# Depthwise convolutions with one of four rounds of blocks computed on VectorE

### What does this kernel compute?

```python
def _dw_sep_conv(x, dw, pw):
    y = conv_general_dilated(x, dw, (1, 1), 'SAME', dimension_numbers=('NCHW', 'OIHW', 'NCHW'),
                             feature_group_count=x.shape[1])
    return einsum('bchw,oc->bohw', y, pw)

h = _batchnorm(x, bn1_g, bn1_b)
qkv = _dw_sep_conv(h, qkv_dw, qkv_pw)
q, k, v = split(qkv, 3, axis=1)
...                                        # k, v resized to 16x16; norms; attn = (q k + bias) * SCALE; o = attn v
o = _dw_sep_conv(o, out_dw, out_pw)
out = o + x
...                                        # batch norm, relu, 1x1 product, residual
```

### What was edited?

A convolution has three rounds on TensorE (`ROUNDS`). The fourth slice of four blocks is computed by VectorE in two pairs, a product and eight multiply-adds with a scalar per channel, in two accumulators (`side`). ScalarE moves blocks 3, 2 and 1 from there to Z with the channels turned in pieces of 32 or 64 partitions; block 0 is written straight to Z. ScalarE evicts all of rounds 0 and 1 and blocks 0 and 1 of round 2, VectorE blocks 2 and 3 of round 2.

```diff
+ROUNDS = CHUNKS - 1
+SIDE = (3, 2, 1, 0)
+Z_ACT, Z_DVE = 4 * ROUNDS - 2 + 3, 3
...
+        side = shared[:, 0:2 * TB].rearrange("p (a n) -> p a n", a=2)
...
+        def taken_by_dve(q, a):
+            return q == ROUNDS - 1 and a >= 2
...
 # ScalarE
                 def take_conv(n):
 
-                    for q in range(CHUNKS):
-                        for a in range(2):
-                            k, half, i, part = combo(q, a)
-                            act.wait_ge(conv_done, convs(n, q, a))
-                            act.activation(Z[:, k, i * TB:(i + 1) * TB], part, ACT.Copy).then_inc(z_by_act, 1)
+                    for q in range(ROUNDS):
+                        if q == ROUNDS - 1:
+                            for x, a in enumerate(SIDE[:3]):
+                                move_side(n, x, a)
+                        for a in range(4):
+                            k, half, i, part = combo(n, q, a)
+                            if not taken_by_dve(q, a):
+                                act.wait_ge(conv_done, convs(n, q, a))
+                                act.activation(Z[:, k, i * TB:(i + 1) * TB], part, ACT.Copy).then_inc(z_by_act, 1)
+
+                def move_side(n, x, a):
+                    k, i = a % KT, a // KT * CHUNKS + CHUNKS - 1
+                    act.wait_ge(side_ready, n * 3 + x + 1)
+                    rows = 2 * QR if a == 2 else QR
+                    for src in range(0, P, rows):
+                        to = (src + a * QR) % P
+                        last = act.activation(Z[to:to + rows, k, i * TB:(i + 1) * TB], side[src:src + rows, x % 2, :], ACT.Copy)
+                        if src + rows < P:
+                            last.then_inc(side_moved, 1)
+                        else:
+                            last.then_inc(z_by_act, 1)
...
 # VectorE
                 def take_conv(n):
 
-                    for q in range(CHUNKS):
-                        for a in range(2, 4):
-                            k, half, i, part = combo(q, a)
+                    side_blocks(n)
+                    q = ROUNDS - 1
+                    for a in range(4):
+                        if taken_by_dve(q, a):
+                            k, half, i, part = combo(n, q, a)
                             dve.wait_ge(conv_done, convs(n, q, a))
                             dve.tensor_copy(Z[:, k, i * TB:(i + 1) * TB], part).then_inc(z_by_dve, 1)
 
+                def side_blocks(n):
+
+                    b, name = n // 2, ("dw1", "dw2")[n % 2]
+                    if n % 2 == 0:
+                        dve.wait_ge(border_ready, 4)
+                        dve.wait_ge(h_by_act, (b + 1) * NTB)
+                        dve.wait_ge(h_by_dve, (b + 1) * NTB)
+                    else:
+                        dve.wait_ge(o_placed, (b + 1) * NTB * KT + KT)
+                    for x in (0, 2):
+                        for t, (dy, dx) in enumerate(TAPS):
+                            for y in (x, x + 1):
+                                a = SIDE[y]
+                                k, i = a % KT, a // KT * CHUNKS + CHUNKS - 1
+                                src = H[:, k, i * ROWS + dy:(i + 1) * ROWS + dy, dx:dx + IMG]
+                                acc = side[:, y % 2, :].rearrange("p (r c) -> p r c", c=IMG)
+                                w = col(name, k * 9 + t)
+                                if t == 0:
+                                    if y == 2:
+                                        dve.wait_ge(z_by_act, n * Z_ACT + 4 * (ROUNDS - 1) + 1)
+                                    if y == 3:
+                                        dve.wait_ge(z_by_act, n * Z_ACT + 4 * (ROUNDS - 1) + 2)
+                                    last = dve.tensor_scalar(acc, src, w, None, ALU.mult)
+                                else:
+                                    dve.wait_ge(dve1_chain, chain1[0] - (0 if t == 8 and y > x else 1))
+                                    dst = acc
+                                    if t == 8 and a == 0:
+                                        dst = Z[:, k, i * TB:(i + 1) * TB].rearrange("p (r c) -> p r c", c=IMG)
+                                    last = dve.scalar_tensor_tensor(dst, src, w, acc, ALU.mult, ALU.add)
+                                if t < 8:
+                                    chain1[0] += 1
+                                    last.then_inc(dve1_chain, 1)
+                                elif a > 0:
+                                    last.then_inc(side_ready, 1)
+                                else:
+                                    last.then_inc(z_by_dve, 1)
...
 # TensorE
                 def convolve(n):
 
 
-                    for q in range(CHUNKS):
+                    for q in range(ROUNDS):
...
-                        if n * CHUNKS + q >= 2:
-                            pe.wait_ge(z_by_act, (n * CHUNKS + q - 1) * 2)
-                            pe.wait_ge(z_by_dve, (n * CHUNKS + q - 1) * 2)
+                        if q >= 2:
+                            pe.wait_ge(z_by_act, n * Z_ACT + 4 * (q - 1))
+                        elif n > 0:
+                            pe.wait_ge(z_by_act, n * Z_ACT)
+                            pe.wait_ge(z_by_dve, n * Z_DVE)
```

More of the change, by code:

```diff
@@ L356, in build @@
         zi_ready = sem("zi_ready")
+        side_ready = sem("side_ready")
+        side_moved = sem("side_moved")
         kv_ready = sem("kv_ready")
@@ L449, in build, with combo @@
         CONSTS1 = 2 * KT * 9 + TILE_HEADS + KT
-        def combo(q, a):
-            return a % KT, a // KT, a // KT * CHUNKS + q, bank[(1 - q % 2) * 4 + a]
+        def combo(n, q, a):
+            return a % KT, a // KT, a // KT * CHUNKS + q, bank[(1 - (n * ROUNDS + q) % 2) * 4 + a]
         def convs(n, q, a):
-            return (n * CHUNKS + q) * 4 + a + 1
-        def z_ready(n):
-            return (n + 1) * CHUNKS * 2
+            return (n * ROUNDS + q) * 4 + a + 1
+        def taken_by_dve(q, a):
+            return q == ROUNDS - 1 and a >= 2
         x_t = x.rearrange("b (k p) h w -> b p k (h w)", p=P)
@@ L717, in fill_h @@
                     if b > 0:
-                        act.wait_ge(conv_done, convs(2 * b - 1, CHUNKS - 1, 3))
+                        act.wait_ge(conv_done, convs(2 * b - 1, ROUNDS - 1, 3))
+                        act.wait_ge(z_by_dve, 2 * b * Z_DVE)
+                        act.wait_ge(side_ready, 2 * b * 3)
                     for i in FILL_ORDER:
@@ L724, in take_conv @@
                 def take_conv(n):
-                    for q in range(CHUNKS):
-                        for a in range(2):
-                            k, half, i, part = combo(q, a)
-                            act.wait_ge(conv_done, convs(n, q, a))
-                            act.activation(Z[:, k, i * TB:(i + 1) * TB], part, ACT.Copy).then_inc(z_by_act, 1)
+                    for q in range(ROUNDS):
[18 more added lines that the diff above has]
+                            last.then_inc(z_by_act, 1)
                 def keys_and_queries(b):
-                    act.wait_ge(conv_done, convs(2 * b, CHUNKS - 1, 3))
+                    act.wait_ge(conv_done, convs(2 * b, ROUNDS - 1, 3))
                     for i in range(NTB):
@@ L1112, in fill_h @@
                     if b > 0:
-                        dve.wait_ge(conv_done, convs(2 * b - 1, CHUNKS - 1, 3))
+                        dve.wait_ge(conv_done, convs(2 * b - 1, ROUNDS - 1, 3))
+                        dve.wait_ge(z_by_dve, 2 * b * Z_DVE)
+                        dve.wait_ge(side_ready, 2 * b * 3)
                     for i in FILL_ORDER:
@@ L1127, in downsample @@
                 def downsample(b):
-                    dve.wait_ge(z_by_act, z_ready(2 * b))
-                    dve.wait_ge(z_by_dve, z_ready(2 * b))
+                    dve.wait_ge(z_by_act, (2 * b + 1) * Z_ACT)
+                    dve.wait_ge(z_by_dve, (2 * b + 1) * Z_DVE)
                     if b > 0:
@@ L1699, in queries @@
                 def queries(b):
-                    pe.wait_ge(z_by_act, z_ready(2 * b))
-                    pe.wait_ge(z_by_dve, z_ready(2 * b))
+                    pe.wait_ge(z_by_act, (2 * b + 1) * Z_ACT)
+                    pe.wait_ge(z_by_dve, (2 * b + 1) * Z_DVE)
                     pe.wait_ge(wq1_ready, 2 * KT)
@@ L1772, in pointwise @@
                 def pointwise(b):
-                    pe.wait_ge(z_by_act, z_ready(2 * b + 1))
-                    pe.wait_ge(z_by_dve, z_ready(2 * b + 1))
+                    pe.wait_ge(z_by_act, (2 * b + 2) * Z_ACT)
+                    pe.wait_ge(z_by_dve, (2 * b + 2) * Z_DVE)
                     for i in range(NTB):
```

### What did one profiled run look like?

One profiled execution on the slowest core, in us unless ns is written; L12 is line 12 of the kernel. 1 busy time (PEld: TensorE's weight loads), 2 busy tenths in 40 slices (PEclk: granted clock), 3 DMA queues, 4 the chain that ended last, 5 costly groups with the idle time before them and its releaser, 6 DMA issues.

```text
span 3074.3 us, 65921 instructions
## 1 busy us (share of the span) xinstructions
PE 2927.0 (95%) x27966; PEld 1599.3 (52%) x27966; DVE 2171.7 (71%) x2692; ACT 1599.8 (52%) x2743; POOL 1790.4 (58%) x845
## 2 busy tenths in 40 slices
PE   5999999999999999999999999999999989999994
PEld 3455555565555555555555555555555553555454
DVE  5788888868777787578788886778777564424554
ACT  3566666656566666366566665666555513131241
POOL 3777777757677777377777776777777720000000
PEclk9999999999999999999999999999999999999997
DMA  3000000000000000000000000000000011000002
GB/s 124 1 1 1 1 1 1 1 1 1 1 1 1 1 1 1 1 1 1 1 1 1 1 1 1 1 1 1 17 12 3 1 20 25 3 2 12 0 1 109
DMA packets 6643, 28.04 MB, mean 9 GB/s; under 512 B 864, under 2 KB 2272, under 8 KB 4320
## 3 DMA queue, kind: packets, MB, share of 16 engines
q1 hardware_dynamic: 6368, 24.00, 2.5%
HBM read 15.61 MB, written 8.39 MB: 8 GB/s over the span
## 4 chain that ended last, share of the span: by engine, by line
PE 87%; ACT 6%; issue 3%; DVE 3%; POOL 1%; DMA 0%; SPq 0%; ACTq 0%; POOLq 0%; DVEq 0%
PE pvo L1590 27%; PE st L1580 26%; PE mx L1559 9%; PE misc L1547 3%; PE mx L1693 3%; ACT arena L631 3%; ACT arena L682 2%; PE mx L1857 1%; PE st L1693 1%; PE mx L1818 1%; PE st L1712 1%; PE mx L1712 1%; PE st L1609 1%; PE st L1780 1%; PE mx L1609 1%
## 5 line engine op out<-in xcount | busy, mean ns | idle before, releaser
L682 ACT ACTIVATE arena<-st 128x512 f32<-128x512 f32 x2048 | 1213.3, 596 | 889.3 <-PE st L1580 870.9
L600 POOL TENSOR_TENSOR arena<-arena 128x1024 f32<-128x1024 f32 x640 | 1512.0, 2363 | 88.5 <-ACT arena L682 41.7
L940 DVE TENSOR_REDUCE arena<-mx 128x1 f32<-128x1024 f32 x1024 | 1200.3, 1215 | 309.2 <-PE mx L1559 300.2
L1580 PE MATMUL st<-arena 128*64 128x512 bf16 x8192 | 1276.2, 380 | 15.1 <-ACT arena L682 14.4
L1590 PE MATMUL pvo<-arena 128*64 128x256 f32 x8192 | 1285.9, 385 | 1.5 <-ACT arena L682 1.4
L1590 PEld LDWEIGHTS pvo<-arena 128*64 128x64 f32 x8192 | 598.3, 136 | 416.8 <-issue 156.1
L1580 PEld LDWEIGHTS st<-arena 128*64 128x64 bf16 x8192 | 504.2, 110 | 379.8 <-ACT arena L682 70.5
L596 POOL TENSOR_TENSOR arena<-arena 128x1024 f32<-128x1024 f32 x64 | 151.1, 2361 | 597.2 <-ACT arena L682 597.2
L1559 PE MATMUL mx<-arena 64*64 64x512 bf16 x4096 | 323.6, 390 | 12.0 <-DVE arena L940 12.0
L618 POOL IOTA arena<- 128x256 f32 x1 | 0.3, 345 | 364.1 <-DVE X L1258 364.1
L1559 PEld LDWEIGHTS mx<-arena 64*64 64x64 bf16 x4096 | 74.8, 105 | 223.4 <-issue 135.6
(11 more groups left out here) (268 smaller groups left out, 1992.6 us busy)
## 6 DMA issues: line engine op xcount, KB each, us to landing
X<-in_x SPq DMA_DIRECT2D x8, 1024.0 KB, 12.6
out<-X SPq DMA_DIRECT2D x8, 1024.0 KB, 9.2
arena<-in_rel_table SPq DMA_DIRECT2D x8, 364.5 KB, 5.5
arena<-in_w_qkv_t SPq DMA_DIRECT2D x1, 768.0 KB, 11.8
arena<-in_w_t SPq DMA_DIRECT2D x2, 288.0 KB, 3.3
arena<-in_w_t SPq DMA_DIRECT2D x1, 384.0 KB, 3.4
arena<-in_w_t SPq DMA_DIRECT2D x2, 192.0 KB, 3.1
arena<-in_w_proj_t SPq DMA_DIRECT2D x1, 256.0 KB, 12.0
```

What stands on the lines that cost most here:

```text
L600: pool.tensor_tensor(acc_pool[:, :, :], acc_pool[:, :, :], prob[:, j % NBUF, :, :], ALU.add).then_inc(pool_sums, 1)
L682: act.activation(prob[:, j % NBUF, c % 2, :], st[:, c % 2, :], ACT.Exp, scale=SCALE0).then_inc(exp_done, 1)
L940: dve.tensor_reduce(part_max[:, u % SUBS, u // SUBS:u // SUBS + 1], mx[u % 2][:, :, :].rearrange("p r n -> p (r n)"), AX.X, ALU.max).then_ ...
L1580: last = pe.matmul(st[half * DH:(half + 1) * DH, c % 2, :], k_side[par][:, first_key:first_key + DH], q_side[:, q_block(g)], start=(k_side ...
```

### How long did it take before?

| | before |
|---|---|
| median of three runs | 3078.49 us |
| the profiled execution: its own time / span of its trace | 3076.08 us / 3074.3 us |
| TensorE (PE) busy, share of the span | 2927.0 us, 95% |
| VectorE (DVE) busy | 2171.7 us, 71% |
| ScalarE (ACT) busy | 1599.8 us, 52% |
| the matmuls of the convolutions (L1693) | 2502.9 to 2835 us of the span |
| the chain that ended last: share of PE | 87% |

### What did the forecast say?

TensorE was taken to bound the stage. Each convolution would gain 0.6 us and lose about 1.75 us to a lower clock behind it, net +1.1 us, 4.5 us over four: 3083 us, range 3073 to 3092.

### What happened to the run time?

The edit hardly moved the run time (+0.4%).

The changed kernel takes 3090.08 us (median of five runs, 3089.17 to 3090.43) against 3076.55 us before, measured beside it: 1.004 times as long, 95% interval 1.0029 to 1.0052. It is slower by 13.5 us, inside the range that was given, but three times the 4.5 us that was forecast. The profiled execution took 3090.43 us, its span 3088.7 us.

What follows compares the result with a forecast made beforehand.

Steps and rivals of the forecast that it cites:

- That the saved round would not shorten a convolution: Second convolution: dropping a round seems to free 9.5 us, but VectorE and ScalarE set the end; only 0.6 of 38.2 gained.
- The terms of that sequence: Convolution's end: evictions from 18.3 to 20.3 us, moves to near 24, multiply-adds to 33.8, last evictions to 37.6.
- the estimate that a multiply-add follows the last in 0.61 us: VectorE's fifteen multiply-adds before block a = 1 is whole: 0.61 us apart, set beside copies at 0.60, ending near 33.8.
- the expected gain of 0.6 us of 38.2: Each convolution would end at about 37.6 us with semaphore hops, against 38.2 before.
- What the clock costs: Product behind each convolution: after TensorE idles some 9 us, clock 0.50 over 3.5 us costs about 1.75 us.
- The sum: Whole kernel: net +1.1 us per convolution, 4.5 us over four, giving 3083 us.
- The slower end: Multiply-adds with two tensor operands behind semaphore waits, 0.72 us apart, add 1.65 us to each convolution's tail: 3090 us.
- no change that matters: Whole kernel: time within 0.2% of before, chance 0.46; slower had 0.40, faster 0.14.

### Why was the prediction right or wrong?

The main cause of the measured outcome (13.5 us slower, 3090.08 us against 3076.55): the round taken from TensorE, some 9.5 us in each of four convolutions, was replaced by a sequence on ScalarE and VectorE that ends no earlier (157.0 us for the four convolutions, 156.4 before), and the pause of 10.4 us that TensorE now has at each end lets its clock fall, which costs 12.0 us in the work behind (427.0 us, 415.0 before).

- *That the saved round would not shorten a convolution* was right, and for the stated reason. The prediction said that VectorE's second pair of blocks must wait until ScalarE has moved the first pair out of the two accumulators, and that this move stands behind the evictions of round 1 (ScalarE's copies of finished blocks from PSUM) in ScalarE's program. In the trace VectorE idles 8.3 to 13.2 us for that move in every convolution, and the pause of TensorE, said to be some 9 us, is 10.4. With four accumulators, and nothing else changed, the kernel took 3040.82 us; with two accumulators and the first moves put ahead of those evictions, 3051.22 us; the changed kernel 3090.08 us.
- *The terms of that sequence* can be laid beside the third convolution, whose first round ran at full clock (times from its start): evictions of round 1 begin at 18.3 us (18.3 said), end at 20.4 (20.3), the six moves end near 24.3 (24), the third of VectorE's four blocks is whole at 34.8 (33.8), the last eviction ends at 38.35 (37.6). The moves took 0.65 us each, within the 0.5 to 0.72 that was given. The step that was off is the estimate that a multiply-add follows the last in 0.61 us, taken from VectorE's copies: fifteen took 9.95 us, 0.66 each, 0.8 us more per convolution. So the expected gain of 0.6 us of 38.2 was none (38.39 us, 38.30 before).
- *What the clock costs* was right in kind and mis-sized; this is the larger error. The prediction took 1.75 us per convolution, half of the 3.5 us for which a window at the start of the stage showed a granted clock of 0.50. But 3.5 us was the width of that window and not the length of the slow stretch: in the same trace 0.50 stands over all of 2502.86 to 2506.80 us. In the changed kernel 0.50 lasted 4.9, 5.6, 5.0 and 5.4 us behind the four pauses, and the first eight matmuls behind a convolution took 6.10 to 6.44 us where they had taken 3.67. The stretches behind the convolutions grew by 4.1, 2.8, 2.2 and 3.0 us, 12.0 together against 7. Behind the first convolution there is a second fall, 0.57 over 4 us in the attention's products, where the kernel before had none. With matmuls of no use put into the pauses, the kernel took 3077.02 us, as long as before the change, and the work behind the convolutions 414.6 us: the clock alone is the loss there. The Trainium skill, "TensorE: Matmul & The Clock Gate", section "What's actually happening", gives 1.2 GHz as the idle state and 2.4 GHz as the busy one; the trace agrees, with 0.50 behind each pause of 10.4 us and 1.00 where the pause was filled.
- *The sum*: four times 0.6 us gained and four times 1.75 us lost made the 4.5 us of the forecast of 3083 us. Measured in the two traces: 0.6 us lost in the convolutions, 12.0 behind them, 1.8 ahead of the first: 14.4 us. The 1.8 us lie in code that the change doesn't touch: 41 us into the span four products of the first layer took 3.66 us, against 1.96 before. Of three variants of the changed kernel two show none of it (2502.9 and 2502.6 us to the first convolution, as 2502.9 before) and one does (2504.6, as 2504.7 after), and the runs of the kernel before alone lie between 3075.74 and 3079.02 us. So it comes and goes from run to run and is not charged to the change; its cause is open.
- *The slower end* that the prediction named, 3090 us, was to come from multiply-adds 0.72 us apart. The time was met by coincidence: they are 0.66 us apart, which is 0.8 us per convolution and not 1.65, and the clock did the rest. That the likeliest case was "no change that matters" was wrong by the size of the clock's term.

### What carries over to other kernels?

When work is moved off the bounding engine, follow the new owner's program in its own order: a buffer that frees only behind a wait for the first engine ties the two engines together again, and a copy placed one step earlier (38.9 us here) or two more buffers (49.3 us) decide whether the move pays. A pause that is made on TensorE costs twice, once as it stands and once at half clock behind it; price it by how much longer the work behind takes, and make sure that the window it is read from reaches to the end of the slow stretch. A shorter pause need not be cheaper: with the copies placed earlier, pauses of about 4 us cost 3.4 and 2.7 us behind them, where those of 10.4 us had cost 2.2 to 4.1, and pauses of 1.4 us cost nothing. Busy time is of no use for this: TensorE was busy 4.00 of 4 us at either clock.

### What did the runs show of the hardware that was not expected?

- Fifteen multiply-adds of VectorE with 512 float32 per partition, a scalar column, the input read in rows from a padded image and each behind a semaphore wait, took 9.95 us, 0.66 each; VectorE's copies of the same size from PSUM follow each other in 0.61. The products that begin each block, with the same scalar column and padded rows but one tensor operand and no wait between them, follow each other in 0.40. Which of the differences (the second tensor operand, the scalar column, the padded rows, the wait, the source) makes up the time was not tried.
- ScalarE's moves, copies from SBUF to other partitions of SBUF, do not overlap: they are 0.63 us long and 0.65 apart, whether they fill 32 partitions or 64. Its copies from PSUM are 0.60 long and 0.49 apart. SBUF as the source is not enough to explain this: in the kernel before, its instructions that fill H from SBUF (128 partitions, a scale and a bias per channel) are 0.81 long and 0.71 apart. Which difference does it was not tried.
- A pause of 2.2 us on TensorE is followed by a lower clock in one convolution and not in the other, in one and the same run. In the changed kernel the granted clock was 0.65 over 4 us from the start of the second convolution and 1.00 from that of the fourth; with TensorE kept busy at the ends of the convolutions it was 1.00 and 0.57, after the same two pauses of 2.2 us. This is why the lengths of those two convolutions change places (40.0 and 38.4 us, then 38.4 and 40.0) though both hold the same work.
